# Other slots and other PSUM banks in a software pipeline of a Mamba-like block and an MLP

## The diff under test

The parts of work are the same and so is the code that performs them; only the tables differ: 207 of 242 slots, and the bank of 42 of 58 uses. Of the curves, the silu of u (b = 0) stood in slot 47 with a gelu (ages -17 and 111) and now stands in slot 41 (-23), that gelu in 49 (113); the silu of z (b = 1) and the gate's first silu (ages 39 and 89) stood in slots 39 and 25 and now both stand in slot 24 (24 and 88).

```diff
 PERIOD = 4 * STEPS
 SUM_LAG = 2
 PE_AT = {
-    ("XT", 0): -35, ("Y01", 0): 26, ("Y23", 0): 35, ("FX", 0): 44, ("DT01", 0): -10, ("DT23", 0): -3,
-    ("OUT", 0): 36, ("PX0", 0): -29, ("PX1", 0): -28, ("BR", 0): -11, ("PZ0", 0): -23, ("PZ1", 0): -14,
-    ("XT", 1): -11, ("Y01", 1): 56, ("Y23", 1): 66, ("FX", 1): 74, ("DT01", 1): 18, ("DT23", 1): 31, ("OUT", 1): 68,
-    ("PX0", 1): 2, ("PX1", 1): 7, ("BR", 1): 20, ("PZ0", 1): 17, ("PZ1", 1): 17, ("W3", 0): 136, ("W3", 1): 137,
-    ("W3", 2): 143, ("W3", 3): 144, ("A", 0): 79, ("V", 0): 92, ("H1", 0): 100, ("H2", 0): 125, ("A", 1): 79,
-    ("V", 1): 92, ("H1", 1): 103, ("H2", 1): 125, ("A", 2): 81, ("V", 2): 92, ("H1", 2): 103, ("H2", 2): 126,
-    ("A", 3): 81, ("V", 3): 93, ("H1", 3): 103, ("H2", 3): 127, ("A", 4): 81, ("V", 4): 93, ("H1", 4): 111,
-    ("H2", 4): 127, ("A", 5): 83, ("V", 5): 94, ("H1", 5): 113, ("H2", 5): 128, ("A", 6): 83, ("V", 6): 98,
-    ("H1", 6): 113, ("H2", 6): 129, ("A", 7): 86, ("V", 7): 99, ("H1", 7): 113, ("H2", 7): 132,
+    ("XT", 0): -33, ("Y01", 0): 26, ("Y23", 0): 35, ("FX", 0): 58, ("DT01", 0): -8, ("DT23", 0): -4, ("OUT", 0): 36,
+    ("PX0", 0): -30, ("PX1", 0): -26, ("BR", 0): -17, ("PZ0", 0): -19, ("PZ1", 0): -29, ("XT", 1): -3,
+    ("Y01", 1): 63, ("Y23", 1): 70, ("FX", 1): 82, ("DT01", 1): 25, ("DT23", 1): 28, ("OUT", 1): 73, ("PX0", 1): 7,
+    ("PX1", 1): 9, ("BR", 1): 18, ("PZ0", 1): 17, ("PZ1", 1): 17, ("W3", 0): 140, ("W3", 1): 143, ("W3", 2): 143,
+    ("W3", 3): 143, ("A", 0): 82, ("V", 0): 86, ("H1", 0): 102, ("H2", 0): 126, ("A", 1): 82, ("V", 1): 88,
+    ("H1", 1): 103, ("H2", 1): 126, ("A", 2): 83, ("V", 2): 88, ("H1", 2): 103, ("H2", 2): 126, ("A", 3): 83,
+    ("V", 3): 90, ("H1", 3): 104, ("H2", 3): 126, ("A", 4): 84, ("V", 4): 94, ("H1", 4): 113, ("H2", 4): 130,
+    ("A", 5): 84, ("V", 5): 94, ("H1", 5): 113, ("H2", 5): 130, ("A", 6): 84, ("V", 6): 95, ("H1", 6): 114,
+    ("H2", 6): 131, ("A", 7): 84, ("V", 7): 97, ("H1", 7): 114, ("H2", 7): 135,
 }
 ACT_AT = {
-    ("XT", 0): -30, ("XH", 0, 0): -26, ("TAP", 0, 0): -26, ("YSUM", 0, 0): 21, ("Z", 0, 0): -6, ("SP_IN", 0, 0): -3,
-    ("SP_OUT", 0, 0): -3, ("XH", 0, 1): -26, ("TAP", 0, 1): -23, ("YSUM", 0, 1): 34, ("Z", 0, 1): -7,
...
-    ("SP_IN", 1, 1): 34, ("SP_OUT", 1, 1): 34, ("B", 1): 26, ("ROOT", 1): 75, ("NORM", 1): 78, ("FX", 1): 81,
...
-    "ROOT2": 150, "NORM2": 162, ("SILU_U", 0): -17, ("SILU_Z", 0): -3, ("SILU_U", 1): 17, ("SILU_Z", 1): 39,
-    ("SILU_GATE", 0): 89, ("SILU_GATE", 1): 91, ("CURVE", 1, 0): 111, ("CURVE", 1, 1): 121, ("CURVE", 2, 0): 130,
-    ("CURVE", 2, 1): 139,
+    ("XT", 0): -33, ("XH", 0, 0): -30, ("TAP", 0, 0): -29, ("YSUM", 0, 0): 20, ("Z", 0, 0): -17,
...
+    ("Z", 0, 1): -27, ("SP_IN", 0, 1): 0, ("SP_OUT", 0, 1): 3, ("B", 0): -16, ("ROOT", 0): 43, ("NORM", 0): 46,
...
+    ("Z", 1, 1): 21, ("SP_IN", 1, 1): 37, ("SP_OUT", 1, 1): 37, ("B", 1): 22, ("ROOT", 1): 81, ("NORM", 1): 83,
+    ("FX", 1): 83, ("GATE_HIGH", 0): 89, ("HIDDEN", 1, 0): 104, ("HIGH", 1, 0): 114, ("HIDDEN", 2, 0): 133,
...
+    ("HIGH", 2, 7): 144, "ROOT2": 161, "NORM2": 165, ("SILU_U", 0): -23, ("SILU_Z", 0): 7, ("SILU_U", 1): 18,
+    ("SILU_Z", 1): 24, ("SILU_GATE", 0): 88, ("SILU_GATE", 1): 93, ("CURVE", 1, 0): 113, ("CURVE", 1, 1): 120,
+    ("CURVE", 2, 0): 133, ("CURVE", 2, 1): 141,
...
 DVE_AT = {
...
-    ("RESIDUAL", 1): 72, ("SCALE", 1): 74, ("FX", 1): 78, ("GATE", 0): 81, ("VALUE", 0): 90, ("GATE", 1): 81,
...
+    ("RESIDUAL", 1): 77, ("SCALE", 1): 80, ("FX", 1): 82, ("GATE", 0): 83, ("VALUE", 0): 87, ("GATE", 1): 84,
...
 BANK = {
...
-    ("OUT", 1): 0, ("H2", 6): 1, ("PX0", 1): 3, ("H2", 7): 2, ("PZ0", 1): 3, ("PX1", 1): 3, ("FX", 1): 0,
-    ("PZ1", 1): 2, ("W3", 0): 2, ("W3", 1): 1, ("Y01", 0): 3, ("DT01", 1): 0, ("BR", 1): 1, ("A", 0): 0,
...
+    ("OUT", 1): 1, ("H2", 6): 1, ("PX0", 1): 0, ("H2", 7): 3, ("PZ0", 1): 2, ("PX1", 1): 2, ("FX", 1): 3,
+    ("PZ1", 1): 0, ("W3", 0): 3, ("W3", 1): 0, ("Y01", 0): 2, ("DT01", 1): 3, ("BR", 1): 1, ("A", 0): 3,
...
```

More of the change, by code:

```diff
@@ L36 @@
 PE_AT = {
[9 rows of a table removed]
[9 rows of a table added]
 }
 ACT_AT = {
-    ("XT", 0): -30, ("XH", 0, 0): -26, ("TAP", 0, 0): -26, ("YSUM", 0, 0): 21, ("Z", 0, 0): -6, ("SP_IN", 0, 0): -3,
-    ("SP_OUT", 0, 0): -3, ("XH", 0, 1): -26, ("TAP", 0, 1): -23, ("YSUM", 0, 1): 34, ("Z", 0, 1): -7,
-    ("SP_IN", 0, 1): 2, ("SP_OUT", 0, 1): 2, ("B", 0): -6, ("ROOT", 0): 39, ("NORM", 0): 41, ("FX", 0): 51,
-    ("XT", 1): -6, ("XH", 1, 0): 7, ("TAP", 1, 0): 9, ("YSUM", 1, 0): 56, ("Z", 1, 0): 19, ("SP_IN", 1, 0): 23,
-    ("SP_OUT", 1, 0): 26, ("XH", 1, 1): 15, ("TAP", 1, 1): 15, ("YSUM", 1, 1): 68, ("Z", 1, 1): 19,
@@ L63 @@
-    ("SILU_GATE", 0): 89, ("SILU_GATE", 1): 91, ("CURVE", 1, 0): 111, ("CURVE", 1, 1): 121, ("CURVE", 2, 0): 130,
-    ("CURVE", 2, 1): 139,
+    ("XT", 0): -33, ("XH", 0, 0): -30, ("TAP", 0, 0): -29, ("YSUM", 0, 0): 20, ("Z", 0, 0): -17,
+    ("SP_IN", 0, 0): -3, ("SP_OUT", 0, 0): -3, ("XH", 0, 1): -26, ("TAP", 0, 1): -25, ("YSUM", 0, 1): 33,
+    ("Z", 0, 1): -27, ("SP_IN", 0, 1): 0, ("SP_OUT", 0, 1): 3, ("B", 0): -16, ("ROOT", 0): 43, ("NORM", 0): 46,
+    ("FX", 0): 60, ("XT", 1): -2, ("XH", 1, 0): 12, ("TAP", 1, 0): 13, ("YSUM", 1, 0): 52, ("Z", 1, 0): 19,
@@ new lines @@
+    ("SP_IN", 1, 0): 28, ("SP_OUT", 1, 0): 29, ("XH", 1, 1): 16, ("TAP", 1, 1): 16, ("YSUM", 1, 1): 71,
+    ("Z", 1, 1): 21, ("SP_IN", 1, 1): 37, ("SP_OUT", 1, 1): 37, ("B", 1): 22, ("ROOT", 1): 81, ("NORM", 1): 83,
+    ("FX", 1): 83, ("GATE_HIGH", 0): 89, ("HIDDEN", 1, 0): 104, ("HIGH", 1, 0): 114, ("HIDDEN", 2, 0): 133,
+    ("HIGH", 2, 0): 134, ("GATE_HIGH", 1): 90, ("HIDDEN", 1, 1): 107, ("HIGH", 1, 1): 116, ("HIDDEN", 2, 1): 128,
+    ("HIGH", 2, 1): 134, ("GATE_HIGH", 2): 95, ("HIDDEN", 1, 2): 107, ("HIGH", 1, 2): 116, ("HIDDEN", 2, 2): 133,
@@ new lines @@
+    ("HIGH", 2, 2): 135, ("GATE_HIGH", 3): 95, ("HIDDEN", 1, 3): 110, ("HIGH", 1, 3): 118, ("HIDDEN", 2, 3): 133,
+    ("HIGH", 2, 3): 139, ("GATE_HIGH", 4): 95, ("HIDDEN", 1, 4): 115, ("HIGH", 1, 4): 121, ("HIDDEN", 2, 4): 138,
+    ("HIGH", 2, 4): 142, ("GATE_HIGH", 5): 96, ("HIDDEN", 1, 5): 116, ("HIGH", 1, 5): 121, ("HIDDEN", 2, 5): 136,
+    ("HIGH", 2, 5): 142, ("GATE_HIGH", 6): 100, ("HIDDEN", 1, 6): 120, ("HIGH", 1, 6): 124, ("HIDDEN", 2, 6): 138,
+    ("HIGH", 2, 6): 143, ("GATE_HIGH", 7): 100, ("HIDDEN", 1, 7): 120, ("HIGH", 1, 7): 124, ("HIDDEN", 2, 7): 141,
@@ L65 @@
+    ("HIGH", 2, 7): 144, "ROOT2": 161, "NORM2": 165, ("SILU_U", 0): -23, ("SILU_Z", 0): 7, ("SILU_U", 1): 18,
+    ("SILU_Z", 1): 24, ("SILU_GATE", 0): 88, ("SILU_GATE", 1): 93, ("CURVE", 1, 0): 113, ("CURVE", 1, 1): 120,
+    ("CURVE", 2, 0): 133, ("CURVE", 2, 1): 141,
 }
 DVE_AT = {
-    ("GATE_Y", 0, 0): 26, ("CONV", 0, 0): -28, ("SOFTPLUS", 0, 0): -3, ("GATE_Y", 0, 1): 33, ("CONV", 0, 1): -20,
-    ("SOFTPLUS", 0, 1): 0, ("RESIDUAL", 0): 35, ("SCALE", 0): 39, ("FX", 0): 51, ("GATE_Y", 1, 0): 59,
@@ L69 @@
-    ("CONV", 1, 0): 9, ("SOFTPLUS", 1, 0): 26, ("GATE_Y", 1, 1): 68, ("CONV", 1, 1): 14, ("SOFTPLUS", 1, 1): 34,
-    ("RESIDUAL", 1): 72, ("SCALE", 1): 74, ("FX", 1): 78, ("GATE", 0): 81, ("VALUE", 0): 90, ("GATE", 1): 81,
-    ("VALUE", 1): 90, ("GATE", 2): 83, ("VALUE", 2): 90, ("GATE", 3): 84, ("VALUE", 3): 91, ("GATE", 4): 84,
-    ("VALUE", 4): 92, ("GATE", 5): 87, ("VALUE", 5): 95, ("GATE", 6): 86, ("VALUE", 6): 96, ("GATE", 7): 89,
-    ("VALUE", 7): 97, "OUT": 145, "SCALE2": 148,
+    ("GATE_Y", 0, 0): 28, ("CONV", 0, 0): -29, ("SOFTPLUS", 0, 0): -3, ("GATE_Y", 0, 1): 33, ("CONV", 0, 1): -26,
@@ new lines @@
+    ("SOFTPLUS", 0, 1): 4, ("RESIDUAL", 0): 36, ("SCALE", 0): 43, ("FX", 0): 59, ("GATE_Y", 1, 0): 70,
+    ("CONV", 1, 0): 13, ("SOFTPLUS", 1, 0): 28, ("GATE_Y", 1, 1): 73, ("CONV", 1, 1): 16, ("SOFTPLUS", 1, 1): 37,
+    ("RESIDUAL", 1): 77, ("SCALE", 1): 80, ("FX", 1): 82, ("GATE", 0): 83, ("VALUE", 0): 87, ("GATE", 1): 84,
+    ("VALUE", 1): 88, ("GATE", 2): 84, ("VALUE", 2): 89, ("GATE", 3): 85, ("VALUE", 3): 93, ("GATE", 4): 85,
+    ("VALUE", 4): 93, ("GATE", 5): 85, ("VALUE", 5): 95, ("GATE", 6): 85, ("VALUE", 6): 95, ("GATE", 7): 86,
@@ L74 @@
+    ("VALUE", 7): 96, "OUT": 145, "SCALE2": 162,
 }
 POOL_AT = {
[L76 to L79, removed]
+    ("PAD", 0): -39, ("KEEP", 0): -10, ("DU01", 0): -1, ("DU23", 0): 12, ("ADD_B", 0): 21, ("PAD", 1): 3,
@@ L80 @@
+    ("KEEP", 1): 21, ("DU01", 1): 31, ("DU23", 1): 40, ("ADD_B", 1): 53, ("LOW", 0, 0): 93, ("LOW", 0, 1): 96,
+    ("LOW", 0, 2): 100, ("LOW", 0, 3): 102, ("LOW", 1, 0): 118, ("LOW", 1, 1): 121, ("LOW", 1, 2): 124,
+    ("LOW", 1, 3): 125, ("LOW", 2, 0): 140, ("LOW", 2, 1): 145, ("LOW", 2, 2): 145, ("LOW", 2, 3): 146,
 }
 SP_AT = {
-    ("STORE_B", 0): -11, ("LOAD_B", 0, 0): -6, ("LOAD_B", 0, 1): -7, ("LOAD_B", 0, 2): 0, ("LOAD_B", 0, 3): 1,
-    ("LOAD_X", 0): -41, ("STORE_B", 1): 23, ("LOAD_B", 1, 0): 23, ("LOAD_B", 1, 1): 23, ("LOAD_B", 1, 2): 24,
@@ L84 @@
[L84 to L88, removed]
@@ L89 @@
-    ("REFILL", 22): 144, ("REFILL", 23): 145,
```

(8 more changed lines are left out.)

## What the kernel has to compute

```python
xz = x @ W_in + b_in
xh, z = jnp.split(xz, 2, axis=-1)                 # 512 and 512
xh = silu(causal depthwise conv of 4 taps of xh + conv_b)
A = -jnp.exp(A_log)                               # 512 x 16
Bmat = (xh @ W_x + b_x)[..., d_state:]            # 16 per token
delta = softplus(xh @ W_dt + b_dt)
# for each token in turn
h = jnp.exp(d_t[:, :, None] * A) * h + d_t[:, :, None] * b_t[:, None, :] * u_t[:, :, None]
y = h.sum(-1)
y = (y + xh * D) * silu(z)
x = layernorm(x + y @ W_out + b_out)
# the MLP; the w are ternary matrices times a row of scales
g = silu(x @ w1.T * w1_s) * (x @ w2.T * w2_s)
g = gelu(g @ h1.T * h1_s)
g = gelu(g @ h2.T * h2_s)
x = layernorm(x + g @ w3.T * w3_s)
```

## The kernel as it stood

| what | value |
|---|---|
| time, median of 3 runs | 2878.93 us (2876.97 to 2879.78) |
| the profiled execution: its time, its span | 2881.48 us, 2879.7 us |
| its mean granted TensorE clock | 0.963 |
| PE busy | 2579.7 us (90%), 13746 instructions |
| ACT busy | 2393.5 us (83%), 4419 |
| DVE busy | 2161.9 us (75%), 3803 |
| POOL busy | 1930.9 us (67%), 1894 |
| chain that ended last | PE 31%, DVE 28%, issue 18%, ACT 17% |
| scans (L1322), 2048 | 1374.2 us, 730 ns each; idle before them 373.7 us, of it 224.9 for ACT's decay |

### Its profile

How to read it: one execution, slowest core, us unless ns; L and a number is a source line. 1 busy time by engine, 2 the same in 40 slices (tenths; PEclk the granted TensorE clock), 3 DMA queues, 4 the chain that set the end, 5 groups by cost and what they waited for, 6 DMA issues and landing times.

```text
span 2879.7 us, 49897 instructions
## 1 busy us (share of the span) xinstructions
PE 2579.7 (90%) x13746; PEld 2133.6 (74%) x13746; DVE 2161.9 (75%) x3803; ACT 2393.5 (83%) x4419; POOL 1930.9 (67%) x1894
## 2 busy tenths in 40 slices
PE   5566999989999999999999899999999899998987
PEld 4455777878777777877777787787778778787765
DVE  4488869697786969778695978869697786969520
ACT  3576898989898888989888898988889898898743
POOL 0376777777676777767776776777677677767622
PEclk7678999999999999999999999999999999999999
DMA  9210323323232332324233232323323232332332
GB/s 365 65 37 30 104 102 114 121 86 107 96 125 89 118 111 85 114 89 133 90 115 110 82 115 91 130 90 121 104 81 123 84 129 97 114 103 98 104 110 81
DMA packets 113135, 307.07 MB, mean 107 GB/s; under 512 B 19392, under 2 KB 39104, under 8 KB 112832
## 3 DMA queue, kind: packets, MB, share of 16 engines
q1 hardware_dynamic: 112832, 303.45, 31.4%
HBM read 274.57 MB, written 20.45 MB: 102 GB/s over the span
## 4 chain that ended last, share of the span: by engine, by line
PE 31%; DVE 28%; issue 18%; ACT 17%; POOL 2%; DMA 2%; DVEq 2%; SPq 1%; ACTq 0%; POOLq 0%
PE bank L1064 15%; DVE h L1322 15%; ACT decay L884 6%; PE ysum L1101 5%; PE bank L1003 4%; PE bank L983 2%; DVE bank L1184 2%; DVE gate L1263 2%; ACT L730 1%; PE bank L1080 1%; DVE u L1184 1%; PE bank L992 1%; POOL drive L678 1%; ACT y_tok L806 1%; ACT a_hi L837 1%
## 5 line engine op out<-in xcount | busy, mean ns | idle before, releaser
L1322 DVE TENSOR_TENSOR_SCAN h<-decay,state,drive 128x256 f32<-128x256 f32 x2048 | 1374.2, 730 | 373.7 <-ACT decay L884 224.9
L678 POOL TENSOR_TENSOR drive<-b_all,du 128x512 f32<-128x512 f32 x1024 | 1307.0, 1286 | 467.5 <-DVE h L1322 416.8
L884 ACT ACTIVATE decay<-delta,a_neg 128x256 f32<-128x256 f32 x2048 | 878.4, 466 | 129.4 <-DVE h L1322 127.5
L1101 PE MATMUL ysum<-ident,h 128*128 128x128 f32 x4096 | 551.9, 276 | 59.1 <-DVE h L1322 35.1
L1101 PEld LDWEIGHTS ysum<-ident,h 128*128 128x128 f32 x4096 | 476.0, 142 | 143.0 <-DVE h L1322 85.6
L1064 PE MATMUL bank<-b_hi,ring 128*128 128x512 f32 x1024 | 415.6, 406 | 22.5 <-issue 17.2
L1064 PE MATMUL bank<-a_hi,ring 128*128 128x512 f32 x1024 | 407.8, 398 | 3.1 <-POOL a_lo L654 1.4
L1064 PE MATMUL bank<-b_lo,ring 128*128 128x512 f32 x1024 | 404.2, 395 | 0.0
L1064 PE MATMUL bank<-a_lo,ring 128*128 128x512 f32 x1024 | 399.6, 390 | 0.0
L654 POOL TENSOR_TENSOR a_lo<-raw_a,a_hi 128x1024 fp32r<-128x1024 f32 x128 | 303.4, 2378 | 82.4 <-ACT a_hi L858 59.6
L983 PE MATMUL bank<-xT,w_in 128*128 128x256 f32 x1024 | 276.2, 421 | 66.6 <-DVE u L1184 45.1
(11 more groups left out here) (105 smaller groups left out, 3614.9 us busy)
## 6 DMA issues: line engine op xcount, KB each, us to landing
ring<-w_scratch SPq DMA_DIRECT2D x320, 512.0 KB, 3.3
b_all<-b_scratch SPq DMA_DIRECT2D x128, 512.0 KB, 4.5
ring<-w_scratch SPq DMA_DIRECT2D x64, 256.0 KB, 2.7
w_scratch<-kept SPq DMA_DIRECT2D x20, 512.0 KB, 13.4
x_tok<-in_L_attn_x SPq DMA_DIRECT2D x32, 256.0 KB, 2.7
stage<-in_L_ffn_h_w SPq DMA_DIRECT2D x16, 512.0 KB, 9.0
xr_old<-xr_new SPq DMA_DIRECT2D x16, 512.0 KB, 4.7
out<-xr_old SPq DMA_DIRECT2D x32, 256.0 KB, 2.2
```

Of the source, the lines that this page charges most:

```text
L678: nc.gpsimd.tensor_tensor(drive[:, j % PAIRS], b_all[:, st:st + 2, :], du[:, g:g + 1, :].broadcast_to([P, 2, T]), ALU.mult).then_inc(drive ...
L884: nc.scalar.activation(decay[decay_slot(t)][:, k], delta[:, g, :], ACT.Exp, scale=a_neg[:, g, st:st + 1]).then_inc(decay_done, 1)
L1101: mm = nc.tensor.matmul(ysum[:, g % 2, c, :], h[:, i % HS, 2 * second + k, c * P:(c + 1) * P], ident[:], start=first, stop=(i % NQ == NQ - ...
L1322: nc.vector.tensor_tensor_scan(h[:, i % HS, 2 * second + k, :], decay[decay_slot(t)][:, k], drive[:, j % PAIRS, k, :], state[:, b, g, st:s ...
```

## Expected

PE plus about 10 us of small waits was taken as the bound. Fewer table loads and a shorter ACT absence gave about 1.1 us a period, 2879 - 17 = 2862 us, other slots and banks counting nothing; range 2825 to 2900.

## Timing with the edit

Change in run time: +1.5%.

The changed kernel took 2921.69 us (median of 4 runs, 2917.81 to 2922.34), the kernel before 2877.95 us beside it: a ratio of 1.0151, 95% interval 1.0139 to 1.0163. It is slower by 1.5%, or 44 us.

What follows compares the result with a forecast made beforehand.

Steps and rivals of the forecast that it cites:

- the other moved slots and banks: All slots and banks besides the curves: no row prices them, so nothing was counted and they set the range's width.
- The 17 us for the loads: ACT's table loads: about 1.1 us a period over sixteen periods on the path, taking 2879 to 2862 us.
- PE with about 10 us of small waits sets the period: Steady period of 167.00 us: no engine full, PE busy 156.68 us, the bound is PE plus about 10 us of waits.
- One table load fewer a period: ACT's curves: 18 table loads a period instead of 19, saving 1.28 us of ACT a period, 20 us in sixteen.
- a longest absence of ACT that shrinks from 6.8 us: ACT away from the scans' decay for curves and table loads: longest absence falls from 6.8 to 5.5 us.
- the split of the pair of silu and gelu: ACT: silu of u goes to slot 41, gelu to slot 49, breaking up the 6.8 us stretch with three loads.
- The strongest way to slower: Slot 82, x1 transpose and first gate matmuls together: PE wait about 2 us a period, 2911 us; slower overall 0.30.

## Review

### Why the prediction was wrong

The forecast of 2862 us took 17 us off for ACT's table loads and counted nothing for the other moved slots and banks, because no row priced them. **That zero is the step that failed.** Two of those moves cost 77 and 61 us, as the times without them show, while the rest of the change gained 88 us; the measured time is 2921.7 us. The 17 us for the loads failed too, but weigh less.

**The main cause of the loss is the second layer norm's new place on DVE.** Its four operations on 4 elements per partition took 0.16 us each; moved by 14 slots they fall into a stretch in which POOL works without a pause, each one ends together with a POOL operation, and they take 6.3 us a period instead of 0.6. The scan behind them, and PE with its sums of states behind the scan, wait: 5.25 us of PE in 13 of the 16 periods. With only these slots put back the changed kernel went from 2921.7 to 2844.4 us; with only the norm's slots moved the kernel before went from 2877.0 to 2925.8 us, as much as the whole loss, and in the old tables. The Trainium skill, "SBUF — State Buffer", section "SBUF: two separate sides", states that a VectorE operation with two inputs in SBUF and a GpSimd operation that reads SBUF contend for a shared pair of ports, which whichever starts first holds for its whole length. The trace agrees in the main: the ends of the stretched operations lie within 0.03 us of the ends of POOL operations, all four have two inputs in SBUF, and the scans, whose decay comes from PSUM, stay at 731 ns. One row goes further: with the norm late in the old tables the first operation took 3.01 us, past the end of the POOL operation that it began beside and up to the end of the next, so that VectorE did not get its turn between the two; this came in 13 periods of that run, while in the changed kernel the first operation ends with the POOL operation that it began beside. An operation with one input in PSUM in this place was not tried.

**The second cause is bank 1.** H2 (0), a product of the MLP's second hidden layer, was given the bank of the transposes that PE issues one slot later, and ACT's copy that frees the bank was moved 8 slots later. In the 11 periods that follow a jump of DVE's loop PE stands 4.1 us for it and 2.2 us for the scans it had held up. With only that copy moved from age 133 to 128 the changed kernel took 2860.5 us. With this and the norm's slots put back together it took 2788.6 us, so the two stops are separate and their costs add (2.57 and 1.96 points of the time before alone, 4.58 together). The other moved slots and banks, taken with the silus, are thus worth 88 us against the kernel before; which of them bring it was not tried.

**The clock adds to each stop.** In the changed kernel the granted clock of a period is 0.96, with two stretches at 1.2 GHz in most periods, 6.8 or 10.2 us long at the stop at bank 1 and 3.4 or 6.8 us at the norm's; the kernel before has one of 3.4 us in most. With the bank freed earlier or the norm put back, the time at 1.2 GHz in the whole run falls from 337 to 256 and 279 us; with both it is 184 us. A 512-column matmul takes 0.63 us in such a stretch and 0.39 us outside.

**The loop's jump was not seen.** DVE stands for about 5 us at each of the 11 jumps in the changed kernel, and this makes ACT, and with it the copy that frees bank 1, late: with DVE's program written out PE's 47.4 us of waits for that bank were 0.0. So written out the changed kernel took 2859.6 us (62 less) and the kernel before 2848.7 us (26 less). Of the loss of 44 us only 11 are left when neither kernel jumps, although the norm's operations are still stretched. The Trainium skill, "Runtime: NRT & Kernel Launch", section "Instruction fetch mechanics", says that a taken branch to a place outside the current window waits for a DMA fetch. The hole goes when the branch goes, which agrees; why it is longer with the new tables no run here separates.

Three removals that each give back 61 to 77 us of a loss of 44 are no contradiction: the loss is what remains when these stops are set against the gain of the other moves, and the jump's share and the bank's overlap. So the loss has no single division into parts; the norm is called the main cause because putting it back gained the most and because moving it alone made the old tables as slow. Jump and norm were not removed together.

Point by point:

- *PE with about 10 us of small waits sets the period.* Right, and the most useful sentence of the forecast: what moved the time was PE's idle time, with DVE's or ACT's busy time only where it reached PE. In the changed kernel PE was busy for only 9 us more in a span that is 40 us longer.
- *One table load fewer a period, and a longest absence of ACT that shrinks from 6.8 us (6.9 by the rows) to 5.5, give about 1.1 us a period, 17 us in all.* The count was right (17 loads fewer in the run), and no run shows the gain. With the two silus put together alone the kernel before became 26 us slower, although two loads a period fell away and ACT worked 37 us less: busy time saved on an engine that does not set the period was counted as time saved. At the gate's silu ACT's 4.5 us away from the decays became 5.5, and the scans' wait for decay rose by 25 us; the silu of z also moved by 15 slots, which may have cost a part. The other half of the step, the split of the pair of silu and gelu, was not tried alone.
- *The other slots and banks have no row that prices them, so they count nothing and only set the width of the range.* This is the step that failed, and the reason why the range of 2825 to 2900 us missed: with the norm's slots put back the kernel took 77 us less, with bank 1 freed earlier 61 us less. There were rows. The kernel before has the same kind of tiny operation at another place, beside POOL (L1242, 1183 ns), and in a free place (L1298, 155 ns); the diff moved L1298. The bank table could be followed to the pair H2 (0) and Y01 (1).
- *The strongest way to slower: gate matmuls directly behind the transposes of x1, 2 us a period, 2911 us.* The time was near by luck, the mechanism was not there: PE's idle time before the gate matmuls (L1049) fell from 34.8 to 3.5 us.

### What to carry to other kernels

Price a move of work between slots by what runs beside it at the new place: look for rows of the same kind of instruction with very different means, since these show what its surroundings do to it. Before counting a saving, ask whether it shortens the idle time of the engine that sets the period; in the kernel before, two table loads a period less, with one silu moved for it, went with 26 us more. In a table of buffers, list for each use the user before it and when that one is released, and look for pairs in which the next claim now follows close behind while the release was moved later. When parts of a change pull both ways, undo the bad ones singly and together; here that gave a kernel 3.1% faster than the one before.

### What was not expected of the hardware

- A VectorE operation on 128x4 elements took 155 to 163 ns at its old place and 1.2 to 3.0 us beside GpSimd operations of 1.3 to 2.4 us, ending with one of them; the one of 3.0 us outlasted one GpSimd operation and ended with the next.
- A jump back of VectorE's loop left it idle for 4.9 to 5.6 us in the changed kernel; writing the program out saved 26 us in the kernel before, where the scan after a jump waits 1.9 to 2.1 us and the profile puts all of it down to other engines.
- A saving of 37 us of ScalarE's busy time, from two table loads a period less, went with 26 us more of time.
